# Summing attention probabilities on GpSimd before the row-sum matmuls: diagonal blocks too, and four blocks at a time in the last chunk

## The chip, the cores and the metric

The kernel runs on one core of a Trainium2 chip. The metric is device time in microseconds of that core. Before the change it is 4672.67 us, the median of 3 runs (4665.74 to 4673.44).

## What is computed

The input is 4 batches of 2048 tokens of width 512, all float32. After a layer norm, two branches are computed from the same normalised rows: causal attention with 16 heads of width 32 and rotary positions, and a mixture of 8 experts with 2 chosen per token. The output is `x + attention * silu(moe)`. What matters here is the softmax of the attention:

```python
scores = jnp.einsum('bhqd,bhkd->bhqk', q, k) / np.sqrt(HEAD_DIM).astype(np.float32)
scores = jnp.where(causal[None, None], scores, -jnp.inf)
attn = jax.nn.softmax(scores, axis=-1)
o = jnp.einsum('bhqk,bhkd->bhqd', attn, v)
```

The softmax needs a maximum and a sum over the keys for each query. This text is about how those sums are taken and inverted.

## The kernel before

The program has five stages behind one another: projection, routing, attention, experts, combination. Only attention is changed.

**Tiling.** Attention makes 16 iterations, one per batch and group of four heads (`QUAD`). In an iteration the 2048 queries are four chunks of 512 (`CH`), and the keys are blocks of 128. Chunk c has the key blocks 0 to 4c+3; the first 4c are full, the last four lie on the diagonal, and of the d-th of these only the columns from 128 d on count. One key block of one chunk is a *round*: 4, 8, 12 and 16 rounds in the chunks, 40 in an iteration. I number the rounds of a chunk j0, j1, and so on.

**A round.** The order of every engine is written out by hand: the class `AttentionPlan` (line 630) puts items into (round, slot), and every engine walks through that list and takes the kinds that are its own. In each round TensorE has, by `ORDER = "TSTSTSTS"`, four T (line 1071: transposed scores of one head, keys on partitions, 512 queries as columns) in turn with four S (line 1048: scores with queries on partitions, for the row maxima of a later round, 19 rounds ahead), then V (line 1081: probabilities of the round before times the values, four heads) and at the end of some rounds Z, a group of sum matmuls (line 1101: a matrix of ones times probabilities, for four heads side by side). T goes through three PSUM buffers, S through three others; V adds up in one buffer, Z in one.

**The other engines.** ScalarE takes the exponential of each T into one of 16 slots for probabilities (line 1015), which are four rounds' worth. It may overwrite the slot of four rounds ago when V and whatever else reads it are done: for full blocks the add of the pair, for diagonal blocks the sum matmul. GpSimd (items A, line 913) adds two neighbouring full blocks of the same head, so that one sum matmul serves two blocks; the pairs have eight slots, two pairs' worth for four heads, and a slot is free again after its sum matmul. The sum matmuls of a pair stand three rounds after its second block, those of a diagonal block one round after it, with 512, 384, 256 and 128 columns. VectorE reduces S to row maxima (line 966).

**The end of a chunk.** ScalarE copies the outputs (Co, line 1021) and the sums (Cz, line 1025) out of PSUM, VectorE inverts the sums in four pieces of 128 columns in four rounds (R, line 991), GpSimd multiplies (O, line 920), and SyncE stores the product (U, line 871). GpSimd also scatters one tile of 128 normalised rows to the experts' order every ten rounds (X): it issues the load of the tile (line 925), three rounds later waits for it and issues two scatters (line 936; a third, line 941, in the first tile of an iteration), and five rounds later waits for those. SyncE loads K and V of the next iteration as soon as the last V of the iteration before is done (K, line 740), Q of each chunk (Q, line 749) and the maxima's rows (W, line 865).

The sums' dates and order are in these lines of the plan:

```python
due += [(self.base[c] + 2 * m + 1 + 3, 0, ("pair", c, m)) for m in range(2 * c)]
due += [(self.base[c] + TPC * c + d + 1, 1, ("diag", c, d)) for d in range(TPC)]
...
put(self.base[c] + 2 * m + 2, h + 0.5, "A", p, h)
```

Every wait is on a counter, and an engine that waits lets nothing pass that stands behind it.

## Time and profile before

| | |
|---|---|
| median of 3 runs | 4672.67 us |
| the profiled execution's own time | 4669.02 us |
| its span, first to last instruction | 4667.3 us |
| mean granted TensorE clock | 0.977 |
| TensorE busy with matmuls | 4459.6 us (96%) |
| VectorE, ScalarE, GpSimd busy | 3034.0, 2416.8, 1867.9 us |
| sum matmuls of pairs (line 1101) | 199.9 us, 1536 instructions |
| sum matmuls of diagonal blocks, 512 / 384 / 256 / 128 columns | 69.4 / 53.0 / 39.4 / 25.7 us, 512 each |
| pair adds (line 913) | 961.1 us, 768 |
| reciprocals of the sums (line 991) | 240.3 us, 256 |
| copies of the sums (line 1025) | 39.9 us, 64 |

"Busy" counts the time in which an instruction of that kind was under way. Matmuls are pipelined, so what one of them adds to the time is read from the starts of its neighbours rather than from its own length. PE is TensorE, DVE is VectorE, ACT is ScalarE, POOL is GpSimd, SP is SyncE. The clock is a share of 2.4 GHz; 0.5 is the lower of its two levels. An arrow with a name behind a row says what an engine's idle time ended with.

### The profile page before, as it was taken

Reading aid. Unit: us, or ns where it says so; the run is one execution under the profiler, and the core shown is the slowest. Engines: PE = TensorE matmul, PEld = TensorE weight load, DVE = VectorE, ACT = ScalarE, POOL = GpSimd, SP = SyncE. Lnnn points to the kernel's source line nnn. Section 1 sums busy time; section 2 is a strip of 40 time slices with the busy share of each in tenths; the row PEclk is TensorE's granted clock in tenths of the full one; section 3 lists DMA queues with packets and bytes.
Section 4 is the critical chain, followed back from the end, with each engine's and each line's share of the span. In section 5 each row is a group of like instructions: output and inputs, shape, how many; then the busy total and the mean of one; then the engine's idle time right before and its main releaser. Section 6 shows DMA issues by size and latency. Waiting matters only on the chain. (4 is left out here: it accounts for less than half of the span.)

```text
span 4667.3 us, 94861 instructions
## 1 busy us (share of the span) xinstructions
PE 4459.6 (96%) x28444; PEld 2942.3 (63%) x28444; DVE 3034.0 (65%) x5340; ACT 2416.8 (52%) x4831; POOL 1867.9 (40%) x1752
## 2 busy tenths in 40 slices
PE   7999977999999999999999999979999999999898
PEld 5777753445444454444444444459999999999633
DVE  4555547777776776776777777536666666666465
ACT  2222221555555555555555555556666666666411
POOL 2333342564545654555545556421111111111353
PEclk9999996999999999999999999989999999999899
DMA  4555555224333133432333322147777777777797
GB/s 175 183 184 188 189 174 116 68 70 96 94 94 85 54 89 92 94 87 61 84 94 89 94 72 66 40 165 234 234 236 234 237 235 235 234 236 237 238 333 268
DMA packets 365137, 710.37 MB, mean 152 GB/s; under 512 B 37456, under 2 KB 70352, under 8 KB 358480
## 3 DMA queue, kind: packets, MB, share of 16 engines
q1 hardware_dynamic: 292544, 529.74, 39.4%
q0 software_dynamic: 26880, 88.10, 5.6%
q10 hardware_dynamic: 45456, 89.14, 5.1%
q8 instruction: 157, 2.57, 0.2%
q14 instruction: 100, 0.82, 0.1%
HBM read 495.05 MB, written 210.76 MB: 151 GB/s over the span
## 5 line engine op out<-in xcount | busy, mean ns | idle before, releaser
L966 DVE TENSOR_REDUCE attend_piece_max<-attend_s_psum 128x1 f32<-128x512 f32 (+3 forms) x2560 | 1422.7, 602 | 596.1 <-PE attend_s_psum L1048 579.4
L1015 ACT ACTIVATE attend_probsT<-attend_t_psum 128x512 f32<-128x512 f32 (+3 forms) x2560 | 1269.9, 536 | 1038.0 <-PE attend_t_psum L1071 1001.6
L913 POOL TENSOR_TENSOR attend_prob_pairs<-attend_probsT 128x512 f32<-128x512 f32 x768 | 961.1, 1279 | 531.7 <-ACT attend_probsT L1015 530.9
L1071 PE MATMUL attend_t_psum<-attend_operands_q_rows,attend_operands_k_rows 98*128 98x512 f32 (+3 forms) x2560 | 1054.8, 414 | 11.3 <-issue 7.4
L1048 PE MATMUL attend_s_psum<-attend_operands_k_rows,attend_operands_q_rows 96*128 96x512 f32 (+3 forms) x2560 | 1041.2, 410 | 12.2 <-ACT attend_probsT L1015 10.1
L1194 DVE TENSOR_TENSOR experts_weights_part<-experts_raw,experts_weights_part 128x512 fp32r<-128x512 f32 x876 | 629.8, 751 | 158.9 <-ACT experts_weights_part L1189 141.8
L1071 PEld LDWEIGHTS attend_t_psum<-attend_operands_q_rows,attend_operands_k_rows 98*128 98x128 f32 x2560 | 499.2, 195 | 312.5 <-ACT attend_probsT L1015 183.2
L1216 POOL TENSOR_TENSOR experts_hidden_part<-experts_hidden,experts_hidden_part 128x256 fp32r<-128x256 f32 x288 | 235.4, 817 | 1074.6 <-ACT experts_hidden_part L1258 1074.6
L1081 PE MATMUL attend_o_psum<-attend_probsT,attend_operands_v_blocks 128*32 128x512 f32 (+3 forms) x5120 | 603.5, 543 | 3.3 <-issue 1.7
L1048 PEld LDWEIGHTS attend_s_psum<-attend_operands_k_rows,attend_operands_q_rows 96*128 96x128 f32 x2560 | 511.0, 200 | 73.8 <-DVE attend_piece_max L966 44.5
L1189 ACT ACTIVATE experts_weights_part<-experts_raw 128x512 fp32r<-128x512 f32 x876 | 506.2, 618 | 21.9 <-DMA experts_raw<-in_wg 20.8
L1301 PE MATMUL experts_gate_psum<-experts_xT_part,experts_weights_part 128*128 128x256 f32 x3456 | 467.7, 285 | 1.6 <-DVE experts_xT_part L1205 1.6
L1301 PE MATMUL experts_up_psum<-experts_xT_part,experts_weights_part 128*128 128x256 f32 x3456 | 462.0, 283 | 0.0
L1301 PEld LDWEIGHTS experts_gate_psum<-experts_xT_part,experts_weights_part 128*128 128x128 f32 x3456 | 439.5, 192 | 7.5 <-issue 2.0
L1301 PEld LDWEIGHTS experts_up_psum<-experts_xT_part,experts_weights_part 128*128 128x128 f32 x3456 | 435.8, 192 | 0.0
L1315 PE MATMUL experts_y_psum<-experts_weights_part,experts_hidden_part 128*128 128x512 f32 x1728 | 405.3, 390 | 0.0
L422 PE MATMUL project_qk_half<-project_xT_part,project_w_part 128*128 128x512 f32 x1536 | 375.8, 398 | 0.0
L1315 PEld LDWEIGHTS experts_y_psum<-experts_weights_part,experts_hidden_part 128*128 128x128 f32 x1728 | 319.8, 188 | 63.4
L1232 DVE TENSOR_TENSOR experts_hidden<-experts_up_psum,experts_gate 128x256 f32<-128x256 f32 x288 | 120.0, 417 | 333.3 <-ACT experts_gate L1254 333.3
L422 PEld LDWEIGHTS project_qk_half<-project_xT_part,project_w_part 128*128 128x128 f32 x1536 | 283.8, 188 | 64.6
L1069 PEld LDWEIGHTS attend_t_psum<-attend_operands_maskT,end_operands_identity_bf 128*128 128x128 bf16 x1024 | 99.8, 97 | 292.9 <-issue 174.0
L991 DVE RECIPROCAL attend_z_sum<-attend_z_sum 128x128 f32<-128x128 f32 x256 | 240.3, 941 | 55.8 <-ACT attend_z_sum L1025 55.8
(132 smaller groups left out, 4281.3 us busy)
## 6 DMA issues: line engine op xcount, KB each, us to landing
experts_raw<-in_wg SPq DMA_DIRECT2D x73, 1024.0 KB, 5.2
experts_raw<-in_wu SPq DMA_DIRECT2D x73, 1024.0 KB, 5.2
experts_raw<-in_wd SPq DMA_DIRECT2D x73, 1024.0 KB, 6.2
attend_operands_k_rows<-kT_parts SPq DMA_DIRECT2D x48, 1024.0 KB, 13.0
attend_operands_q_rows<-qT_parts SPq DMA_DIRECT2D x192, 256.0 KB, 4.8
experts_x_rows<-sorted_rows SPq DMA_DIRECT2D x73, 512.0 KB, 7.4
expert_rows<-experts_y_rows ACTq DMA_DIRECT2D x72, 512.0 KB, 7.6
qT_parts<-project_rotated_part SPq DMA_DIRECT2D x128, 256.0 KB
```

Source lines behind the costliest of these rows:

```text
L422: last = nc.tensor.matmul(qkp[2 * (r % 2) + h][:, :], w[w2][:, k, col:col + P], xT[n][a][:, k, :], start=m == 0, stop=m == 3 * KD - 1)
L913: nc.gpsimd.tensor_tensor(pair[:, mine % AR, :], pt[:, a % PR, :], pt[:, b % PR, :], ALU.add)\
L966: nc.vector.tensor_reduce(mx[:, s, h, t, piece:piece + 1], s_ps[i % SU][:, 0:w], AX, ALU.max).then_inc(s_used, 1)
L991: nc.vector.reciprocal(zf[:, n % 2, cols], zf[:, n % 2, cols]).then_inc(inverted, 1)
L1015: nc.scalar.activation(pt[:, i % PR, 0:w], t_ps[i % TR][:, 0:w], ACT.Exp, scale=SCALE)\
L1048: last = nc.tensor.matmul(dst[:, 0:w], qt[c][0:KQ, h, t * P:(t + 1) * P], kt[par][0:KQ, h, piece * CH:piece * CH + w], start=piece < c, st ...
L1071: nc.tensor.matmul(dst[:, 0:CH - off], kt[par][0:KM, k, kb * P:(kb + 1) * P], qt[c][0:KM, k, off:CH], start=not diag, stop=True, skip_grou ...
L1081: last = nc.tensor.matmul(o_ps[h * DH:(h + 1) * DH, off:CH], vt[par][:, kb, h * DH:(h + 1) * DH], pt[:, (n * QUAD + h) % PR, 0:CH - off], ...
L1189: nc.scalar.activation(wp[n][0][:, m, k, :], raw[:, m, k, :], ACT.Copy).then_inc(w_hi, 1)
L1194: nc.vector.tensor_tensor(wp[n][1][:, m, k, :], raw[:, m, k, :], wp[n][0][:, m, k, :].bitcast(f32), ALU.subtract).then_inc(w_lo, 1)
L1301: last = nc.tensor.matmul(dst[:, 0:BLK], wp[n][w2][:, m, k, f * P:(f + 1) * P], xT[n][a][:, k, :], start=s == 0, stop=s == 3 * KD - 1)
L1315: last = nc.tensor.matmul(yps[t][:, :], hp[n][a][:, k, t * P:(t + 1) * P], wp[n][w2][:, 2, k, :], start=k == 0 and s == 0, stop=k == KD - ...
```

## The change

Three things change. The diagonal blocks of a chunk are now added by GpSimd too: of the first diagonal block its first 128 columns go to a sum matmul of their own ("head"); the rest, 384 columns, is added to the second block, and 256 and 128 columns of that sum to the third and fourth, and the result goes through one sum matmul of 384 columns ("tri"). In chunk 3, full blocks are added up four at a time (three adds one after the other into the same slot), in chunks 1 and 2 two at a time as before (`TOGETHER`). The sums are inverted in turned form: VectorE transposes the sum buffer in blocks of 32 by 32, takes the reciprocal of one column per block, and transposes it back, spread over 32 columns. ScalarE's copy of the sums (Cz) goes, and the product O and its store stand one round earlier. The core of the diff:

```diff
+TOGETHER = (2, 2, 2, 4)
...
-            due += [(self.base[c] + 2 * m + 1 + 3, 0, ("pair", c, m)) for m in range(2 * c)]
-            due += [(self.base[c] + TPC * c + d + 1, 1, ("diag", c, d)) for d in range(TPC)]
+            base, tri, size = self.base[c], TPC * c, TOGETHER[c]
+            for kb in range(0, tri, size):
+                group = ("sum", c, kb, size)
+                due.append((base + kb + size + 2, 0, group))
+                adds += [(base + kb + step + 2, group, step) for step in range(size - 1)]
+            due += [(base + tri + (1 if c else 2), 1, ("head", c, tri, 1)),
+                    (base + tri + TPC + 1, 2, ("tri", c, tri, TPC))]
+            adds += [(base + tri + step + 2, ("tri", c, tri, TPC), step) for step in range(TPC - 1)]
...
-                put(self.base[c] + 2 * m + 2, h + 0.5, "A", p, h)
+                put(r, h + 0.5, "A", n, h)
...
-            put(end + 1, 2.5, "Cz", c)
-            for k, (r, slot) in enumerate(((1, 3.55), (2, 3.55), (3, 3.55), (4, 3.55))):
-                put(end + r, slot, "R", c, k)
-            put(end + 5, 3.7, "O", c)
-            put(end + 5, 3.8, "U", c)
+            for k, r in enumerate((2, 3, 3)):
+                put(end + r, 0.05 if k == 0 else 3.55, "R", c, k)
+            put(end + 4, 3.7, "O", c)
+            put(end + 4, 3.8, "U", c)
...
                         pool.wait_ge(t_used, own * NTB + b + 1)
-                        before = mine - AR
-                        if before >= 0:
-                            group = p.groups.index(p.pairs[before // QUAD])
-                            pool.wait_ge(z_done, own * NZ + group + 1)
...
+                        if step == 0:
+                            before = bank_before(rank, AR // QUAD, len(p.summed))
+                            back = own if before >= 0 else own - 1
+                            reached(pool, z_done, back * NZ + p.groups.index(p.summed[before]) + 1)
                         else:
...
+                            earlier = p.adds.index((group, step - 1))
+                            pool.wait_ge(added, own * NA + earlier * QUAD + k + 1)
+                        w = CH if what == "sum" else (TPC - 1 - step) * P
+                        dst = sums_of[:, (rank * QUAD + k) % AR, 0 if what == "sum" else step * P:][:, 0:w]
+                        first = dst if step else pt[:, a % PR, CH - w:CH]
+                        nc.gpsimd.tensor_tensor(dst, first, pt[:, b % PR, 0:w], ALU.add).then_inc(added, 1)
                     elif kind == "O":
                         pool.wait_ge(o_cp, own * CPB + n + 1)
-                        pool.wait_ge(inverted, (own * CPB + n + 1) * 4)
+                        pool.wait_ge(z_back, own * CPB + n + 1)
...
                     elif kind == "R":
-                        dve.wait_ge(z_cp, own * CPB + n + 1)
-                        cols = slice(k * P, (k + 1) * P)
-                        nc.vector.reciprocal(zf[:, n % 2, cols], zf[:, n % 2, cols]).then_inc(inverted, 1)
+                        if k == 0:
+                            dve.wait_ge(z_done, own * NZ + p.groups.index(("tri", n, TPC * n, TPC)) + 1)
+                            nc.vector.transpose(zt[:, :, :].rearrange("p b j -> p (b j)"), z_ps[:, :])\
+                                .then_inc(z_cp, 1)
+                        elif k == 1:
+                            dve.wait_ge(z_cp, own * CPB + n + 1)
+                            nc.vector.reciprocal(zr[:, :], zt[:, :, 0]).then_inc(inverted, 1)
+                        else:
+                            dve.wait_ge(inverted, own * CPB + n + 1)
+
+                            reached(dve, ot_done, own * CPB + n - 1)
+                            nc.vector.transpose(zf[:, n % 2, :].rearrange("p (b j) -> p b j", j=DH),
+                                                zr[:, :].rearrange("p (b o) -> p b o", o=1)
+                                                .to_broadcast([P, CH // DH, DH])).then_inc(z_back, 1)
...
-                        if p.pair_of(r) is None:
-                            reached(act, z_done, back * NZ + p.group_of(r) + 1)
-                        else:
-                            reached(act, paired, back * NA + p.pair_of(r) * QUAD + k + 1)
+                        reached(act, added, back * NA + p.add_of(r) * QUAD + k + 1)
+                        if p.head_of(r) is not None:
+                            reached(act, z_done, back * NZ + p.head_of(r) + 1)
...
-                    elif kind == "Cz":
-                        act.wait_ge(z_done, own * NZ + 1 + max(
-                            g for g, group in enumerate(p.groups) if group[1] == n))
-                        nc.scalar.activation(zf[:, n % 2, :], z_ps[:, :], ACT.Copy).then_inc(z_cp, 1)
...
-                        if what == "pair":
-                            mine = p.pairs.index(p.groups[n]) * QUAD
-                            pe.wait_ge(paired, own * NA + mine + QUAD)
+                        if what != "head":
+                            pe.wait_ge(added, own * NA + (p.add_after(p.groups[n]) + 1) * QUAD)
+                            rank = p.summed.index(p.groups[n])
                         for h in range(QUAD):
-                            if what == "pair":
-                                off, src = 0, pair[:, (mine + h) % AR, :]
+                            if what == "head":
+                                lo, hi, src = 0, P, pt[:, ((p.base[c] + TPC * c) * QUAD + h) % PR, :]
                             else:
-                                off = m * P
-                                src = pt[:, ((p.base[c] + TPC * c + m) * QUAD + h) % PR, :]
+                                lo, hi, src = (0 if what == "sum" else P), CH, sums_of[:, (rank * QUAD + h) % AR, :]
```

`add_of` names the add that reads a block last, `head_of` the head group of a first diagonal block, `add_after` a group's last add.

## Rows read from the trace of the kernel before

**Rows 1.** Windows view, one iteration: busy us and instructions by engine, clock

```profile
core 0: us, PE busy (x) PEld busy (x) DVE busy (x) ACT busy (x) POOL busy (x), PEclk, DMA share, GB/s
1512.00:1655.00 143.00, 142.24 (x997) 70.57 (x995) 105.37 (x195) 83.10 (x171) 77.25 (x70) 1.00 0.31 78
```

**Rows 2.** Timeline of TensorE around chunk 3: start us, length us

```profile
1582.67 0.50 PE L1071 MATMUL attend_t_psum<-attend_operands_q_rows,attend_operands_k_rows 98*128 98x512 f32 x1
...
1594.12 1.07 PE L1081 MATMUL attend_o_psum<-attend_probsT,attend_operands_v_blocks 128*32 128x512 f32 x8
1595.00 1.04 PE L1101 MATMUL attend_z_psum<-attend_prob_pairs,attend_operands_ones 128*32 128x512 f32 x8
1595.97 0.50 PE L1071 MATMUL attend_t_psum<-attend_operands_q_rows,attend_operands_k_rows 98*128 98x512 f32 x1
...
1598.03 1.07 PE L1081 MATMUL attend_o_psum<-attend_probsT,attend_operands_v_blocks 128*32 128x512 f32 x8
1599.03 0.50 PE L1071 MATMUL attend_t_psum<-attend_operands_q_rows,attend_operands_k_rows 98*128 98x512 f32 x1
...
1631.88 1.04 PE L1101 MATMUL attend_z_psum<-attend_prob_pairs,attend_operands_ones 128*32 128x512 f32 x8
...
1656.46 1.06 PE L1081 MATMUL attend_o_psum<-attend_probsT,attend_operands_v_blocks 128*32 128x512 f32 x8
```

**Rows 3.** Timeline of GpSimd in the same iteration

```profile
1514.66 10.00 POOL L913 TENSOR_TENSOR attend_prob_pairs<-attend_probsT 128x512 f32<-128x512 f32 x8
...
1583.98 4.99 POOL L913 TENSOR_TENSOR attend_prob_pairs<-attend_probsT 128x512 f32<-128x512 f32 x4 [14.16 <-ACT attend_probsT L1015]
...
1597.26 1.29 POOL L913 TENSOR_TENSOR attend_prob_pairs<-attend_probsT 128x512 f32<-128x512 f32 x1 [0.31 <-ACT attend_probsT L1015]
...
1599.24 3.76 POOL L913 TENSOR_TENSOR attend_prob_pairs<-attend_probsT 128x512 f32<-128x512 f32 x3
1604.51 5.00 POOL L913 TENSOR_TENSOR attend_prob_pairs<-attend_probsT 128x512 f32<-128x512 f32 x4 [1.51 <-ACT attend_probsT L1015]
...
1612.05 5.00 POOL L913 TENSOR_TENSOR attend_prob_pairs<-attend_probsT 128x512 f32<-128x512 f32 x4
```

**Rows 4.** Timeline of TensorE: gaps ahead of an instruction, in brackets

```profile
1494.16 0.42 PE L1071 MATMUL attend_t_psum<-attend_operands_q_rows,attend_operands_k_rows 98*128 98x384 f32 x1 [1.47 <-issue]
...
4451.61 44.40 PE L1450 MATMUL combine_s_psum<-combine_wo,combine_attn_chunk 128*128 128x512 f32 x96 [3.44 <-DMA combine_x_chunk<-in_x]
```

**Rows 5.** Windows view behind such gaps (columns as in rows 1)

```profile
1494.00:1501.30 7.30, 7.14 (x31) 3.11 (x30) 3.09 (x5) 2.94 (x6) 0.00 (x0) 0.53 1.02 215
...
4451.61:4457.21 5.60, 5.60 (x7) 2.42 (x8) 4.42 (x8) 2.52 (x4) 2.15 (x3) 0.52 1.01 331
...
4501.50:4505.00 3.50, 3.50 (x5) 1.35 (x4) 2.37 (x4) 2.52 (x4) 0.40 (x2) 0.53 1.03 356
```

**Rows 6.** Instructions of two GpSimd lines: min/median/max ns

```profile
L1216 POOL TENSOR_TENSOR experts_hidden_part<-experts_hidden,experts_hidden_part x288: 737/856/866, 3101.2 to 4378.2; 128x256 fp32r<-128x256 f32 x144
...
L913 POOL TENSOR_TENSOR attend_prob_pairs<-attend_probsT x768: 1255/1280/1317, 795.6 to 3052.4; 128x512 f32<-128x512 f32 x192
```

**Rows 7.** Timeline of GpSimd, last chunk of the last iteration

```profile
3017.64 4.97 POOL L913 TENSOR_TENSOR attend_prob_pairs<-attend_probsT 128x512 f32<-128x512 f32 x4 [10.97 <-ACT attend_probsT L1015]
...
3067.65 1.26 POOL L920 TENSOR_TENSOR attend_attn_out<-attend_o_sum,attend_z_sum 128x512 f32<-128x512 f32 x1 [14.01 <-issue]
```

**Rows 8.** Groups of instructions, two of VectorE: busy us, mean ns, idle before

```profile
L966 DVE TENSOR_REDUCE attend_piece_max<-attend_s_psum 128x1 f32<-128x512 f32 x1792 | 1111.7, 681 | 379.0 <-PE attend_s_psum L1048 376.2
...
L991 DVE RECIPROCAL attend_z_sum<-attend_z_sum 128x128 f32<-128x128 f32 x256 | 240.3, 941 | 55.8 <-ACT attend_z_sum L1025 55.8
```

**Rows 9.** DMA view: issues, KB each, median us to landing

```profile
attend_operands_k_rows<-kT_parts SPq DMA_DIRECT2D x48, 1024.0 KB, 13.0
...
attend_xn_tile<-xn_rows POOLq DMA_DIRECT2D x64, 256.0 KB, 3.1
...
combine_first_choice<-expert_rows,combine_row_index POOLq DMA_INDIRECT x64, 5.8
```

More of the change, by code:

```diff
@@ L659, in __init__ @@
         self.NZ = len(self.groups)
-        self.pairs = [g for g in self.groups if g[0] == "pair"]
-        self.NA = len(self.pairs) * QUAD
+        adds.sort(key=lambda g: g[0])
+        self.adds = [g[1:] for g in adds]
+        self.NA = len(self.adds) * QUAD
+        self.summed = [g for g in self.groups if g[0] != "head"]
         at = {}
@@ L681, in __init__ @@
             put(r, 5, "Z", n)
-        for p, (_, c, m) in enumerate(self.pairs):
+        for n, (r, _, _) in enumerate(adds):
             for h in range(QUAD):
-                put(self.base[c] + 2 * m + 2, h + 0.5, "A", p, h)
+                put(r, h + 0.5, "A", n, h)
         for c in range(CPB):
@@ L704, in part, with add_of, head_of, add_after @@
         return [item for item in self.body if item[1] in kept]
-    def group_of(self, r):
+    def add_of(self, r):
         c, kb = self.rounds[r]
-        full = kb < TPC * c
-        return self.groups.index(("pair", c, kb // 2) if full else ("diag", c, kb - TPC * c))
-    def pair_of(self, r):
+        group = next(g for g in self.summed if g[1] == c and g[2] <= kb < g[2] + g[3])
+        return self.adds.index((group, max(0, kb - group[2] - 1)))
+    def head_of(self, r):
         c, kb = self.rounds[r]
-        return self.pairs.index(("pair", c, kb // 2)) if kb < TPC * c else None
+        return self.groups.index(("head", c, kb, 1)) if kb == TPC * c else None
+    def add_after(self, group):
+        return max(n for n, (g, _) in enumerate(self.adds) if g == group)
 class AttentionOperands:
@@ L1086, in run @@
                     elif kind == "Z":
-                        what, c, m = p.groups[n]
+                        what, c, _, _ = p.groups[n]
                         first = n == 0 or p.groups[n - 1][1] != c
@@ L1091, in run @@
                             reached(pe, z_cp, own * CPB + c)
[L1092 to L1094 removed]
+                        if what != "head":
+                            pe.wait_ge(added, own * NA + (p.add_after(p.groups[n]) + 1) * QUAD)
+                            rank = p.summed.index(p.groups[n])
                         for h in range(QUAD):
[L1096 to L1102 removed]
+                            if what == "head":
+                                lo, hi, src = 0, P, pt[:, ((p.base[c] + TPC * c) * QUAD + h) % PR, :]
+                            else:
+                                lo, hi, src = (0 if what == "sum" else P), CH, sums_of[:, (rank * QUAD + h) % AR, :]
+                            last = nc.tensor.matmul(z_ps[h * DH:(h + 1) * DH, lo:hi], ones[:, :],
+                                                    src[:, 0:hi - lo], start=first, stop=final,
                                                     skip_group_check=True)
```

26 lines of the change are left out of this document (12 added, 14 removed).

## The prediction, made before the changed kernel was run

> **What bounds the kernel now.** I first read the attention stage in one steady iteration (there are 16, one for each batch and group of four heads). The windows view shows TensorE busy for 142.2 of 143 us at full clock, VectorE for 105, ScalarE for 83, GpSimd for 77 [rows 1]. So TensorE's instruction order is the time here, and a matmul taken out of it is worth what it occupies. GpSimd is second in question only because the change gives it work; 77 us is what it has to start from. Second, TensorE's timeline around a few rounds of chunk 3 prices a sum matmul and dates the rounds [rows 2]. Third, GpSimd's timeline in the same chunk prices its adds and what stands between them [rows 3]. I count rounds of chunk 3 as j0 to j15.
>
> **Taken from TensorE.** From a V group to the next T it is 1.00 us without a sum group behind it (1598.03 to 1599.03) and 1.85 us with one of 512 columns (1594.12 to 1595.97) [rows 2]. So a sum group costs 0.85 us, and by columns 0.64, 0.43 and 0.21 us for 384, 256 and 128. Diagonal blocks: 512+384+256+128 columns become 128 (head) and 384 (added triangle), which saves 768 columns, 1.28 us per chunk. Chunk 3: six pairs become three groups of four, 3 x 0.85 = 2.56 us. An iteration saves 4 x 1.28 + 2.56 = 7.68 us; 16 of them would be 123 us if nothing took its place.
>
> **Given to GpSimd: the groups of four.** A 512-column add is followed by the next after 1.245 us (eight in 10.00 us, the last lasting 1.28), and the first starts 1.31 us after the T of its second block (1582.67, 1583.98) [rows 2, 3]. In chunk 3, blocks 0 to 11 need 3 x 3 steps x 4 heads = 36 adds, against 24 before: 35 x 1.245 + 1.28 = 44.9 us. In program order three things stand between them: the product O of chunk 2 (priced like an add, 1.24 us), the issue of an xn tile (from the end of the add ahead of it, 1597.26 + 1.29, to 1599.24: 0.69 us) and its two scatters (from 1604.51 + 5.00 to 1612.05: 2.5 us) [rows 3]. The chain is 49.3 us, and GpSimd is never ahead of it after the first add. The last group's sum matmul stands at the end of j14, and TensorE waits there for all four heads. Before, it got from the T of j1 to that point in 1631.88 - 1582.67 = 49.2 us [rows 2]. After, pairs are gone from j4, j8 and j12 (-2.56), the 512-column diagonal of j13 is 128 wide (-0.64), and chunk 2's triangle is added in j1 (+0.64): 46.65 us. GpSimd arrives at 1.31 + 49.3 + 0.1 for the signal (an estimate) = 50.7. **TensorE stands still for 4.0 us in every iteration.** A part of this, about 1.2 us, shows up ahead of it, in j14 itself: ScalarE may not write block 14 before the adds of block 10 have read that slot, so T waits for its PSUM buffer; what is left at the sum matmul is a gap of some 2.7 us. The buffers cannot hold it off: four rounds of probabilities and two groups of sums are all there is.
>
> **What the gap does to the clock.** Gaps of 1.47 us in attention and 3.44 us in the last stage were each followed by TensorE at its lower level, 1.2 of 2.4 GHz [rows 4]. Three stretches right behind such gaps show granted clocks of 0.53, 0.52 and 0.53 over 7.3, 5.6 and 3.5 us [rows 5]; the lost full-speed time, length times one minus the clock, is 3.4, 2.7 and 1.6 us. My gap lies between the two kinds, so I take the middle one, 2.7 us, with 1.6 and 3.4 as ends. TensorE is the bound after the gap, so this is paid in full.
>
> **The triangle.** Three adds per head of 384, 256 and 128 columns. A 256-column GpSimd instruction (a subtract of the experts' stage) took 737 to 866 ns; the 512-column adds of attention keep to 1255 to 1317, so nothing there disturbs them, and I take the shortest of the 256-column ones [rows 6]. On the straight line through 737 and 1280 the three take 1.01, 0.74 and 0.47 us; less 0.03 of overlap each, that is 8.5 us for four heads. Ends: 7.7 (by columns alone) and 9.9 (through the median, 856). The Trainium skill, GPSIMD Engine Reference, section Specifications, says that GpSimd contends with VectorE instructions of two SBUF inputs. By that rule the longer ones would be those that met the experts' two-input subtracts, and 737 the price in attention, whose reductions read one PSUM operand; if the rule did not hold and the median were the undisturbed price, it would be 9.9 us. The trace agrees with it as far as the narrow spread of the adds goes. Either way it is hidden: after the last four-group GpSimd needs 8.5 (9.9) us for chunk 3's triangle, and TensorE reaches that sum two rounds on, 9.7 us later, 12.4 with the slow clock (three rounds, less the diagonal matmuls taken out). If that cover went, each us would cost 16.
>
> Chunk 0 is the narrow place behind it, since its rounds are few. Counted from the end of chunk 3's last four-group, GpSimd does 8.5 (triangle), 0.7 (xn issue), 8.5 (chunk 0's triangle) and 2.5 + 1.3 (scatters; three in this tile) = 21.5 us. TensorE comes to chunk 0's triangle after 1656.46 + 0.88 - 1631.88 = 25.5 us, less 3.4 for matmuls removed, plus 0.85 for the two added, plus 2.7 for the clock [rows 2]: 25.6. Hidden, with 4.1 us over. Chunks 1 and 2 carry 5.0 us of adds per two rounds of 6 to 7 us: GpSimd has caught up there before chunk 3 begins.
>
> **The last iteration** has no score matmuls beside its chunk 3, so its rounds are shorter and GpSimd decides to the end. Its first add was at 3017.64, its O at 3067.65 [rows 7]. After: 3017.6 + 49.3 = 3066.9; triangle 8.5, sum matmul 0.8, inversion 1.7 (two 512-wide passes at VectorE's 0.68 and a small one [rows 8]), O at 3078. So it ends 10.5 us later than before, counted from its own start.
>
> **Edits that I cost at nothing.** VectorE loses four reciprocals of 0.94 us per chunk and gets two transposes and a small reciprocal (same rows). No row shows a 512-wide transpose; between nothing and the 3.76 us removed there is no loss, and the nearest 512-wide row is the reduction, 0.68, so about 1.6 us. Cover: VectorE is idle 38 us in 143 and three PSUM buffers stand between it and TensorE; without them it would be at most 0.7 us per chunk. Its first step now waits for the sum matmul itself, and reductions queue behind it; those are of the same round, which TensorE has not begun. ScalarE loses a copy of 512 columns per chunk and waits for the adds in place of sum matmuls (counted above). O and its store go one round earlier; on GpSimd O still follows the triangle's adds of the next chunk, and on SyncE the maxima's loads behind that store have seven rounds to spare. The number of DMAs is unchanged.
>
> **The sum,** against the profiled execution's own time, 4669.0 us (3.7 below the median of the runs shown): -(15 x 7.68) - 3.84 for the last iteration's chunks 0 to 2 = -119; +15 x 4.0 = +60; +15 x 2.7 = +40.5; +10.5 for the last chunk. That is -8, so 4661 us; with the clock's ends 4645 to 4672.
>
> **Rivals.**
> - *The clock stays up.* Then the 40.5 us are not paid: about 4621 us. The Trainium skill, TensorE: Matmul & The Clock Gate, section "Why this matters for your kernels", warns of gaps longer than the one I expect, which speaks for this. Against it: shorter gaps were followed by the low level in the rows above, and these I follow. 0.14.
> - *GpSimd keeps up.* The four-groups hide wholly and all is kept: 4669 - 123 + 3 = about 4550. It needs adds under 1.15 us apart; nothing in the trace shows one below 1.24. 0.06.
> - *Slower: chunk 0's triangle becomes a second stall.* GpSimd, late now, issues the xn tile when the next iteration's K and V loads go out; before, it was idle and issued it rounds earlier. The scatters wait for that tile in order, with chunk 0's adds behind them. It decides from a landing of about 10 us (the 4.1 us of reserve, and 5.8 until GpSimd gets there). An undisturbed tile lands in 3.1 us, a gather beside the last stage's loads in 5.8, K itself in 13.0 [rows 9]. At 13 us the stall is 3 us and a second fall of the clock 2.7: 15 x 5.7 = 86, 4747 us; from 11 us on about 4680. The gather is nearest in kind (GpSimd's queue), so 0.15.
> - That sums of four are simply not what is executed is excluded: the order is written out in full.
>
> **Chances.** Forecast 0.45; about 0.2% (9.3 us) is what a measurement of this kernel can tell from no change, and of the forecast's own span 0.20 lies beyond that and 0.25 within. The two faster rivals add 0.20, the slower one 0.15. The remaining 0.20 is for small waits not seen here, 0.10 within and 0.10 slower. Faster 0.40, same 0.35, slower 0.25. The range goes from 4615 (takes in the full clock, leaves out the 4550) to 4730 (most of the second stall). The likeliest case alone is 4645 to 4672.
>
> **What would show it.** Right: adds in chunk 3 without idle time on GpSimd; a wait of TensorE on the adds of 2 to 4 us once per iteration at the sum matmul of j14; granted clock near 0.5 behind it; iterations of about 142 us. Wrong: no wait there (adds quicker or started earlier), a wait at chunk 0's triangle, a full clock behind the gap, or VectorE named as the releaser of TensorE.

## The result, and the profile after

The changed kernel takes **4833.9 us** (median, 4829.5 to 4837.8) against 4673.1 us for the kernel before on the same chip: a ratio of 1.036, with a 95% interval of 1.0347 to 1.0373. It is slower by 161 us; 4661 us was forecast, and the range ended at 4730. The profiled execution took 4833.4 us, with a span of 4831.7. Part 1 of its page, busy time by engine:

```profile
PE 4420.3 (91%) x27036; PEld 2929.1 (61%) x27036; DVE 3135.7 (65%) x5276; ACT 2389.3 (49%) x4767; POOL 2631.5 (54%) x2712
```

TensorE has 1408 matmuls fewer than before (28444, busy 4459.6 us), as the diff says, but lost only 39 us of busy time, though the matmuls taken out were priced at 123: what remains ran more slowly. And it stands still 9% of the span where it was 4%. The windows view by iteration, from one chunk-0 copy of the output sum to the next (columns as in [rows 1]):

```profile
1553.30:1708.10 154.80, 140.69 (x905) 69.79 (x904) 112.07 (x188) 80.83 (x165) 124.87 (x131) 0.93 0.32 79
1708.10:1860.50 152.40, 138.29 (x905) 68.91 (x904) 111.84 (x188) 80.59 (x165) 124.83 (x131) 0.94 0.31 78
```

The kernel before has 142.24 of 143 busy at a clock of 1.00 [rows 1]; here some 14 us of each iteration are gaps, and the granted clock is 0.93. GpSimd went from 77 to 125 us, which is the work that the change gives it. But VectorE also grew, from 105 to 112, although four reciprocals of 0.94 us per chunk left it and the two transposes and the small reciprocal that came take 1.7 together. Its line rows (count, min/median/max ns) of before show two short steps on the row maxima, 16 columns each, that had never lasted over 176 ns:

```profile
L979 DVE TENSOR_SCALAR attend_neg_max_parts<-attend_row_max x64: 174/174/176, 739.8 to 3004.3; 128x16 fp32r<-128x16 f32 x64
...
L981 DVE SCALAR_TENSOR_TENSOR attend_neg_max_parts<-attend_row_max,attend_neg_max_parts x64: 174/175/176, 740.0 to 3004.5; 128x16 fp32r<-128x16 f32 x64
```

The same two after, with mean ns in the view of groups (busy us, mean ns, idle before):

```profile
L1004 DVE SCALAR_TENSOR_TENSOR attend_neg_max_parts<-attend_row_max,attend_neg_max_parts 128x16 fp32r<-128x16 f32 x64 | 125.8, 1966 | 2.2
L1002 DVE TENSOR_SCALAR attend_neg_max_parts<-attend_row_max 128x16 fp32r<-128x16 f32 x64 | 103.4, 1616 | 2.2
```

The waits view between 800 and 3200 us (waited us, times, longest) shows what TensorE stands behind: it waits for the maxima of line 989, which queue behind these steps on VectorE, and hardly at all for GpSimd's sums.

```profile
PE attend_s_psum L1077 <- DVE attend_piece_max L989: 210.3, 37, 8.9
POOL attend_prob_sums L937 <- PE attend_z_psum L1129: 94.1, 15, 12.7
PEld attend_z_psum L1129 <- POOL attend_prob_sums L937: 10.0, 42, 0.3
```

The timeline shows the two places where this happens in every iteration (start us, length us; VectorE, GpSimd and TensorE of each together). The first six rows are in the middle of chunk 3; those from 1698.21 on are in chunk 0 and chunk 1 of the next iteration:

```profile
1658.58 5.70 DVE L1002 TENSOR_SCALAR attend_neg_max_parts<-attend_row_max 128x16 fp32r<-128x16 f32 x1
1664.32 0.17 DVE L1004 SCALAR_TENSOR_TENSOR attend_neg_max_parts<-attend_row_max,attend_neg_max_parts 128x16 fp32r<-128x16 f32 x1
...
1654.37 9.88 POOL L937 TENSOR_TENSOR attend_prob_sums<-attend_prob_sums,attend_probsT 128x512 f32<-128x512 f32 x8
1664.41 1.04 POOL L959 DMA_INDIRECT sorted_rows<-attend_xn_tile,attend_row_index  x1 [0.16 <-issue]
...
1660.05 0.39 PE L1100 MATMUL attend_t_psum<-attend_operands_q_rows,attend_operands_k_rows 98*128 98x512 f32 x1
1665.46 0.80 PE L1077 MATMUL attend_s_psum<-attend_operands_k_rows,attend_operands_q_rows 96*128 96x512 f32 x1 [5.02 <-DVE attend_piece_max L989]
...
1698.21 3.91 POOL L937 TENSOR_TENSOR attend_prob_sums<-attend_probsT 128x384 f32<-128x384 f32 x4 [6.08 <-PE attend_z_psum L1129]
...
1706.59 3.75 POOL L937 TENSOR_TENSOR attend_prob_sums<-attend_prob_sums,attend_probsT 128x256 f32<-128x256 f32 x7
1710.31 1.25 POOL L943 TENSOR_TENSOR attend_attn_out<-attend_o_sum,attend_z_inverse 128x512 f32<-128x512 f32 x1
1711.53 4.90 POOL L937 TENSOR_TENSOR attend_prob_sums<-attend_probsT 128x512 f32<-128x512 f32 x4
...
1708.11 8.37 DVE L1004 SCALAR_TENSOR_TENSOR attend_neg_max_parts<-attend_row_max,attend_neg_max_parts 128x16 fp32r<-128x16 f32 x1
...
1717.44 0.80 PE L1077 MATMUL attend_s_psum<-attend_operands_k_rows,attend_operands_q_rows 96*128 96x512 f32 x1 [8.93 <-DVE attend_piece_max L989]
```

The step of 5.70 us ends at 1664.28, and GpSimd's run of adds at 1664.25. The step of 8.37 us, in chunk 1's first round, ends at 1716.48, and the adds at 1716.43. A step that needs 0.17 us lasts until GpSimd's back-to-back adds stop; the reductions queue behind it, and TensorE runs out of score buffers. Sixteen steps of line 1002 and fourteen of line 1004 last over 5 us, all others at most 0.3. The second place has a helper: chunk 0's triangle (from 1698.21) starts 6.08 us late, because it waits for a sums slot that chunk 3's triangle held (13 groups over two slots), and so runs into chunk 1.

What follows the gaps is the second half of the loss. The windows view around them:

```profile
1660.40:1665.40 5.00, 0.04 (x1) 0.00 (x0) 4.86 (x5) 0.73 (x2) 4.84 (x5) 0.87 0.01 3
1665.40:1670.00 4.60, 4.54 (x14) 2.08 (x15) 2.49 (x5) 0.86 (x2) 4.27 (x5) 0.50 0.33 117
1670.00:1675.00 5.00, 5.00 (x22) 1.67 (x20) 2.08 (x3) 1.52 (x3) 5.00 (x5) 0.57 0.00 0
...
1717.40:1722.00 4.60, 4.56 (x19) 1.49 (x20) 2.33 (x4) 0.00 (x0) 0.00 (x0) 0.50 0.83 179
1722.00:1727.00 5.00, 5.00 (x28) 2.90 (x30) 4.15 (x8) 3.84 (x8) 0.97 (x1) 0.99 0.01 1
```

TensorE is busy throughout these windows but at 1.2 in place of 2.4 GHz: 4.6 x 0.50 + 5.0 x 0.43 = 4.5 us lost behind the first gap, 2.3 behind the second. With the gaps themselves that is 5.0 + 8.9 + 4.5 + 2.3 = 20.7 us in an iteration. The iteration of 154.8 us agrees: it is 12.5 longer than the 142.3 that most iterations before took, and 7.68 us of matmuls were to go from it, 20.2 together.

### The profile page after: what moved, and what is told of

It reads as the page before. It is cut to its first block and busy times, and to the rows that moved or that the text cites. A ratio compares the mean times of both kernels' runs of the same rounds, so it can differ in the third digit from the quotient of the medians.

```text
span 4831.7 us, 94991 instructions
## 1 busy us (share of the span) xinstructions
PE 4420.3 (91%) x27036; PEld 2929.1 (61%) x27036; DVE 3135.7 (65%) x5276; ACT 2389.3 (49%) x4767; POOL 2631.5 (54%) x2712
## 5 line engine op out<-in xcount | busy, mean ns | idle before, releaser
L1077 PE MATMUL attend_s_psum<-attend_operands_k_rows,attend_operands_q_rows 96*128 96x512 f32 (+3 forms) x2560 | 1062.8, 419 | 212.9 <-DVE attend_piece_max L989 211.6
L937 POOL TENSOR_TENSOR attend_prob_sums<-attend_probsT 128x512 f32<-128x512 f32 (+1 forms) x832 | 969.5, 1193 | 465.3 <-ACT attend_probsT L1048 370.5
L1100 PE MATMUL attend_t_psum<-attend_operands_q_rows,attend_operands_k_rows 98*128 98x512 f32 (+3 forms) x2560 | 1077.0, 423 | 3.2 <-ACT attend_probsT L1048 3.1
L937 POOL TENSOR_TENSOR attend_prob_sums<-attend_prob_sums,attend_probsT 128x512 f32<-128x512 f32 (+2 forms) x896 | 762.9, 883 | 3.7 <-ACT attend_probsT L1048 3.3
L1100 PEld LDWEIGHTS attend_t_psum<-attend_operands_q_rows,attend_operands_k_rows 98*128 98x128 f32 x2560 | 512.4, 201 | 329.6 <-ACT attend_probsT L1048 161.5
L1077 PEld LDWEIGHTS attend_s_psum<-attend_operands_k_rows,attend_operands_q_rows 96*128 96x128 f32 x2560 | 525.5, 205 | 273.7 <-DVE attend_piece_max L989 240.7
L1110 PE MATMUL attend_o_psum<-attend_probsT,attend_operands_v_blocks 128*32 128x512 f32 (+3 forms) x5120 | 636.3, 570 | 4.3 <-issue 2.1
L312 POOL TENSOR_TENSOR project_rotated<-project_rope_products 128x512 f32<-128x512 f32 x64 | 82.8, 1294 | 370.4 <-DVE project_rope_products L288 283.5
```

Source lines behind the costliest of these rows:

```text
L937: nc.gpsimd.tensor_tensor(dst, first, pt[:, b % PR, 0:w], ALU.add).then_inc(added, 1)
L1077: last = nc.tensor.matmul(dst[:, 0:w], qt[c][0:KQ, h, t * P:(t + 1) * P], kt[par][0:KQ, h, piece * CH:piece * CH + w], start=piece < c, st ...
L1100: nc.tensor.matmul(dst[:, 0:CH - off], kt[par][0:KM, k, kb * P:(kb + 1) * P], qt[c][0:KM, k, off:CH], start=not diag, stop=True, skip_grou ...
L1110: last = nc.tensor.matmul(o_ps[h * DH:(h + 1) * DH, off:CH], vt[par][:, kb, h * DH:(h + 1) * DH], pt[:, (n * QUAD + h) % PR, 0:CH - off], ...
```

## The experiments

Two theories at first. **P**: VectorE's two steps cannot run while GpSimd adds, and wait for a pause. **Q**: VectorE is late because its new transpose waits for the sum matmul. Later runs take the change apart, and ask how long such a wait is. Each timed ratio below, and each difference in us, is to the kernel before, run on the same chip.

**e1_reduce_form: the two steps in another form.** The changed kernel; the maxima are written beside the two results, and both steps become reductions over slices of one SBUF tensor:

```diff
...
-                        nc.vector.tensor_scalar(high, top, -1.0, None, ALU.mult).then_inc(m_hi, 1)
+                        nc.vector.tensor_reduce(high, mneg[:, s, 2:3, :, :].bitcast(f32)
+                                                .rearrange("p a h t -> p h t a"), AX, ALU.max, negate=True)\
+                            .then_inc(m_hi, 1)
                         dve.wait_ge(m_hi, done)
-                        nc.vector.scalar_tensor_tensor(out=low, in0=top, scalar=-1.0, in1=high.bitcast(f32),
-                                                       op0=ALU.mult, op1=ALU.subtract).then_inc(m_lo, 1)
+                        with nc.allow_low_precision(reason="low part of a split"):
+                            nc.vector.tensor_reduce(low, mneg[:, s, 0:3:2, :, :].bitcast(f32)
+                                                    .rearrange("p a h t -> p h t a"), AX, ALU.add, negate=True)\
+                                .then_inc(m_lo, 1)
...
```

> The changed kernel with one edit: the two short steps on the row maxima (16 columns; before this a multiplication by -1 and a multiply-subtract of two SBUF tensors) are written as negated reductions, which read one SBUF tensor. Theory P (VectorE's two steps wait for a pause in GpSimd's back-to-back adds): each takes about 0.2 us instead of up to 8.4, TensorE's 210 us of waiting for score maxima go, the granted clock returns to 0.97 or more, and the time falls from 4834 to between 4600 and 4700 us; if my forecast of GpSimd's lateness in chunk 3 was right, a wait of TensorE on the adds of up to 4 us per iteration then shows at the sum matmul of round j14, and the time is near 4661. Rival Q (VectorE is late because its new transpose waits for the sum matmul with the reductions queued behind it, 86 us): no change, 4834 us.

Measured: 4726.1 us, 1.0130 (1.0113 to 1.0147). The steps are short again (groups view):

```profile
L1005 DVE TENSOR_REDUCE attend_neg_max_parts<-attend_neg_max_parts 128x16 fp32r<-128x32 f32 x64 | 11.9, 187 | 2.2
L1000 DVE TENSOR_REDUCE attend_neg_max_parts<-attend_neg_max_parts 128x16 fp32r<-128x16 f32 x64 | 10.9, 170 | 2.2
```

Sixty of the 128 steps run while GpSimd adds or multiplies, and none takes over 189 ns. TensorE's waits for VectorE fall from 210.3 to 11.9 us: the changed kernel was 160.8 us above the kernel before and this one is 60.1, so the form of two instructions of 0.17 us is worth 101 us. The Trainium skill, SBUF — State Buffer, section Who interferes with whom, says that a VectorE instruction with two SBUF inputs, and tensor_scalar in its two-port modes, contend with GpSimd, while a reduction on trn2 does not; these rows agree, though they do not show in which mode the tensor_scalar ran. Now the stall that was forecast comes out from behind the other one. Timeline of e1, TensorE at the end of j14, then GpSimd:

```profile
1641.27 0.85 PE L1112 MATMUL attend_o_psum<-attend_probsT,attend_operands_v_blocks 128*32 128x384 f32 x8
1645.51 1.94 PE L1131 MATMUL attend_z_psum<-attend_prob_sums,attend_operands_ones 128*32 128x512 f32 x8 [3.38 <-POOL attend_prob_sums L936]
...
1596.30 4.99 POOL L936 TENSOR_TENSOR attend_prob_sums<-attend_probsT 128x512 f32<-128x512 f32 x4 [1.83 <-ACT attend_probsT L1050]
...
1635.57 9.88 POOL L936 TENSOR_TENSOR attend_prob_sums<-attend_prob_sums,attend_probsT 128x512 f32<-128x512 f32 x8
1645.42 3.86 POOL L936 TENSOR_TENSOR attend_prob_sums<-attend_probsT 128x384 f32<-128x384 f32 x4
```

GpSimd's chain runs from 1596.30 to 1645.42, 49.1 us with no pause over 0.3, and TensorE stands 3.38 us for its last sum. The windows view behind that gap:

```profile
1641.00:1645.50 4.50, 1.12 (x11) 0.30 (x10) 0.73 (x2) 0.41 (x2) 4.50 (x5) 0.83 0.02 4
1645.50:1650.00 4.50, 4.50 (x18) 1.91 (x19) 1.37 (x2) 0.83 (x3) 4.50 (x6) 0.50 0.00 0
1650.00:1655.00 5.00, 5.00 (x21) 2.41 (x20) 2.72 (x5) 1.47 (x3) 4.53 (x10) 0.50 0.60 130
1655.00:1660.00 5.00, 5.00 (x25) 2.73 (x23) 2.53 (x5) 2.66 (x5) 0.00 (x0) 0.50 0.69 168
1660.00:1665.00 5.00, 5.00 (x25) 1.78 (x24) 1.35 (x4) 0.98 (x2) 0.16 (x1) 0.55 1.03 203
1665.00:1670.00 5.00, 5.00 (x47) 2.81 (x45) 4.54 (x8) 2.65 (x8) 4.85 (x6) 1.00 1.01 206
```

The lower level lasts nearly 20 us: (4.5 + 5 + 5) x 0.50 + 5 x 0.45 = 9.5 us of full-speed time, where the forecast had 2.7.

**e2_pairs_only: no groups of four.** `TOGETHER = (2, 2, 2, 4)` becomes `(2, 2, 2, 2)`.

> The changed kernel with groups of two in chunk 3 too; the row maxima's steps as in the changed kernel. P: chunk 3's adds leave GpSimd pauses again, and with 16 groups in place of 13 chunk 0's triangle no longer shares its slots with chunk 3's, so that both long waits of VectorE shrink to under 3 us: 4590 to 4660 us. Q: the transposes and their wait stay, so over 4750 us.

Measured: 4692.2 us, 1.0058 (1.0041 to 1.0075). That missed the expectation: GpSimd has pauses in chunk 3 now, and the wait there is gone, but the one at chunk 1's first round stays, since chunk 0's triangle, the product O and chunk 1's first pairs still run together. Timeline of e2 (run of adds, step, gap):

```profile
1515.20 1.27 POOL L943 TENSOR_TENSOR attend_attn_out<-attend_o_sum,attend_z_inverse 128x512 f32<-128x512 f32 x1
1516.44 4.90 POOL L937 TENSOR_TENSOR attend_prob_sums<-attend_probsT 128x512 f32<-128x512 f32 x4
...
1515.65 5.73 DVE L1002 TENSOR_SCALAR attend_neg_max_parts<-attend_row_max 128x16 fp32r<-128x16 f32 x1
...
1522.56 0.79 PE L1077 MATMUL attend_s_psum<-attend_operands_k_rows,attend_operands_q_rows 96*128 96x512 f32 x1 [6.20 <-DVE attend_piece_max L989]
```

**e3_reduce_pairs: both edits.**

> The changed kernel with the two short VectorE steps in the form that reads one SBUF tensor, and with sums of two blocks in every chunk, so only the diagonal blocks are new for GpSimd. Theory P (VectorE's two steps wait for GpSimd's adds; groups of four make GpSimd late in chunk 3; nothing else costs): both costs are gone, and what stays is the four times 1.28 us that the diagonal blocks take from TensorE, 82 us in 16 iterations: 4575 to 4610 us, two steps at 0.2 us, TensorE never waiting over 1.5 us for GpSimd at a sum matmul. Rival Q (the turned inversion or the late triangle of chunk 0 costs by itself): 4640 us or more, with a wait of TensorE at chunk 0's triangle or a gap behind the inversion.

Measured: **4570.9 us**, 0.9789 (0.9772 to 0.9805): faster than both kernels, just below the range expected. Windows by iteration, and TensorE's waits:

```profile
1617.50:1754.70 137.20, 136.34 (x930) 68.16 (x929) 98.09 (x189) 80.44 (x166) 110.64 (x119) 1.00 0.35 88
```

```profile
PE attend_s_psum L1079 <- DVE attend_piece_max L988: 12.5, 29, 0.7
...
PE attend_z_psum L1131 <- POOL attend_prob_sums L936: 1.8, 1, 1.8
```

The clock is 1.00, and the iteration is 137.1 us against 142.3 in the undisturbed ones of before: 5.2, for the 4 x 1.28 = 5.12 us of matmuls taken out. That is 83 of the 99.5 us. The rest is that seven of the first fifteen iterations of before took 143.3 to 147.9 us, and nearly all of e3's took 137.1. In each of these seven TensorE has one gap of 0.9 to 1.8 us that waits for nothing the profile shows; the one of 1494.16 in [rows 4] is among them, and behind three of the seven the clock is low, as there [rows 5]. The first six, in every second iteration, are in t1 and in each kernel with spare adds too, and in none with the added diagonal blocks (the changed kernel, e1 to e4). Why they go there is not shown, and the forecast had no term for it. From e3 (-99.5) to e1 (+60.1) it is 160 us: so much the groups of four cost, net.

**e4_reduce_3banks: a third slot for the sums.** e1 with `PR, AR, SU, TR = 16, 12, 3, 3` (8 before), so that chunk 0's triangle should not wait for chunk 3's.

> The changed kernel with the two steps in the one-tensor form and with three slots for the groups' sums in place of two, so chunk 0's triangle does not wait for the sum matmul of chunk 3's triangle. If that wait is what still holds the kernel with two slots at 4726 us: 4660 to 4690. If the stall at j14 and the low clock behind it hold it: 4710 to 4730, with the wait of about 3.4 us at j14 unchanged and GpSimd merely done earlier with chunk 0.

Measured: 4723.4 us, 1.0113 (1.0096 to 1.0129), the same as e1 within the intervals. The edit missed its aim: the kernel has 13 groups, and the 13th falls on the first slot with three slots as with two, so GpSimd still waits 10.4 us there. The gap at j14 is 3.36 us, as in e1. What that wait for a slot costs was not measured by itself.

**t1_turned_only: the inversion alone.** The kernel before with the two transposes and the small reciprocal in place of ScalarE's copy and the four reciprocals (the diff's kind R, its waits, and O two rounds earlier); all adds and sum matmuls as before.

> The kernel before with the turned inversion of the sums alone (two transposes and a small reciprocal in place of a copy and four reciprocals, and the product two rounds earlier); the adds and the sum matmuls stay as they were. If these edits cost nothing, as the prediction has it: within 10 us of the kernel before, 4660 to 4680 us. If VectorE's new wait for the sum matmul holds up the maxima behind it: 4685 us or more, with TensorE waiting for VectorE's maxima in the round after a chunk's end.

Measured: 4675.1 us, 1.0012 (1.0000 to 1.0023). Undisturbed iterations take 142.6 us against 142.3. e1 had kept the inversion and its waits, and TensorE's waits for VectorE were gone there. So theory Q falls: VectorE's wait for the sum matmul is no cause of the 161 us.

**f1 and f2: the contention in the kernel before.** Four spare adds of zeros, which nothing reads, on GpSimd at chunk 1's first round, where its steps come; f2 has the steps in the form of e1 as well.

```diff
+        put(self.base[1], 0.05, "F", 0)
...
+                    elif kind == "F":
+                        pool.wait_ge(t_used, own * NTB + p.base[1] * QUAD + 1)
+                        for j in range(4):
+                            nc.gpsimd.tensor_tensor(spare[:, j, :], zero[:, :], zero[:, :], ALU.add)
```

> The kernel before, with four more adds of 512 columns on GpSimd in each iteration, into a spare tile that nothing reads, at the first round of chunk 1, just ahead of the adds of pairs that stand there; nothing else is changed. GpSimd has 65 us to spare per iteration. P: VectorE's step on chunk 2's maxima, which falls into that run, waits 7 to 12 us for its end, TensorE stands still for 5 to 10 us and its clock falls: 4673 + 15 x (8 to 13) = 4790 to 4870 us. Q: VectorE has no transposes and no wait on the sum matmul here, so no change, within 10 us of 4673.

> The same kernel with the four spare adds, and the row maxima's two steps as negated reductions. P: the steps no longer wait, within 15 us of 4673. If something else in the spare adds costs time (their writes, a later pair add), it stays above 4700 us.

Measured: f1 4709.4 us, 1.0098 (1.0081 to 1.0115); f2 4668.5 us, 1.0003 (0.9994 to 1.0013). So idle GpSimd time filled with adds that nobody needs costs 43 us, and costs nothing once the two steps are reductions. But f1 missed the size: its steps waited 0.6 and 1.0 us (longest 714 and 966 ns), about one add of 1.01 us each, and not a run.

**What sets the length of the wait.** f3 to f7 put eight spare adds of two tensors at that place, one property at a time: f3 `zero + zeros` without semaphores, f4 each waiting for the one before, f5 each raising a semaphore, f6 in place, f7 each raising and each waiting for semaphores raised long ago.

> The kernel before, with eight spare adds of 512 columns that nothing reads, from two different SBUF tensors, run back to back on GpSimd without semaphores between them, from the first round of chunk 1 in every iteration, where VectorE's two short steps fall into them. If a step waits until the whole run of adds ends: a wait of 3 to 7 us each iteration, 4760 to 4860 us. If it waits at most for the add that is under way: two waits of at most 1.3 us each, 4690 to 4740 us, with each step's end at the border of an add.

> The same eight spare adds, but each waits for the semaphore that the one before it raises, as the chained adds of the change do. If the semaphores make the difference between one add and a whole run, it is the run without them that is cheap (4690 to 4740 us) and this one dear (4760 to 4860 us), or the other way round, since a wait for a semaphore leaves a pause between the adds; if they make none, both take the same time within 15 us.

> The kernel before, with the eight spare adds back to back as in the run without semaphores (4722 us), but each raises a semaphore when it ends, as the change's adds do; nothing waits for it. If raising a semaphore is what keeps VectorE out between two adds: a wait of 4 to 8 us in every iteration, 4760 to 4860 us. If not: one wait of at most 1.3 us at a time, 4690 to 4740 us.

> The same eight spare adds without semaphores, but in place: each adds a tensor to its own destination, as the second and third steps of the change's groups do. If adding in place keeps VectorE out between adds: 4760 to 4860 us. If not: 4690 to 4740 us, waits of at most 1.3 us that end at the border of an add.

> The same eight spare adds, each raising a semaphore and each waiting for two that were raised long ago, the form of the change's adds apart from their tiles. If waits already met are what keeps VectorE out: 4760 to 4860 us, with one of the two steps at 4 to 8 us. If it is something else in the change's adds (their tiles, or adding in place): 4690 to 4740 us.

Measured: 4722.3 (4699 to 4743), 4689.5, 4705.7, 4707.9 and 4714.1 us (4697 to 4734). No step lasts over 1.22 us in any of the five traces, and in f4, where the chain leaves pauses (eight adds take 10.82 us, not 9.9), none over 0.33. What f4 still costs, 19 us, is TensorE's wait for the delayed pair adds (19.9 us in its waits view). So neither semaphores nor adding in place make a step wait for a whole run in these traces. The times of f3 and f7 spread over 44 and 38 us and one execution of each was traced, so longer waits in the others are not excluded. Two further runs, two executions each: k1 begins twelve adds of zeros two rounds earlier; k2 is f7 with one input taken from a tile of probabilities, as in the change.

> The kernel before with twelve spare adds that each wait and raise as the change's do, but begun two rounds earlier, so that GpSimd has been adding without a pause for 6 to 9 us when VectorE's two steps come. If VectorE is let in between two adds only early in a run: a step of 4 us or more in this run, most of what is left of it, and TensorE waiting for VectorE in every iteration. If the length of the run behind it does not matter: steps of at most 1.3 us again.

> The kernel before with the eight spare adds at the place of the earlier runs, waiting and raising, but one input is a tile of probabilities that ScalarE writes, as in the change. If the tiles are what keeps VectorE out: a step of 4 us or more. If not: steps of at most 1.3 us.

Measured: 4800.2 us, 1.0288 (1.0258 to 1.0318), and 4824.1 us, 1.0339 (1.0264 to 1.0414). Both bring the whole run back, and most of the change's loss, in a kernel that still does all of its own work as before: steps of 5.8 us in k1 and 7.3 us in k2. TensorE waits for the maxima again, in k1 and then in k2, and not for sums that the spare adds delay:

```profile
PE attend_s_psum L1062 <- DVE attend_piece_max L980: 102.7, 16, 8.4
...
PE attend_s_psum L1059 <- DVE attend_piece_max L977: 119.6, 16, 8.0
```

Three last runs, one execution each, shift the adds of f7 and k2 by a short add ahead of them.

> The run with eight waiting and raising adds of zeros, with one add of 128 columns ahead of them, which moves the borders between the adds by some 0.45 us against VectorE's steps. If the moment at which the step comes decides: a step of 4 us or more is possible here although the tiles are zeros. If the tile decides: at most 1.3 us as before.

> The same with a lead of 256 columns, some 0.7 us: if the moment decides, another wait than with the 128-column lead, from nothing to the whole run; if the tile decides, at most 1.3 us.

> The run whose adds read a tile of probabilities, with the lead of 128 columns. If the tile decides: a step that waits to the end of the run again, some 6 to 8 us. If the moment decides: the same wait as with zeros and the same lead.

Measured: 4706.9, 4720.0 and 4799.1 us. Timeline of p1 (zeros, one meeting), then of p3 (probabilities, two meetings):

```profile
1231.87 9.91 POOL L927 TENSOR_TENSOR attend_spare<-attend_zero_rows,attend_more_zeros 128x512 f32<-128x512 f32 x8
...
1233.89 0.53 DVE L992 TENSOR_SCALAR attend_neg_max_parts<-attend_row_max 128x16 fp32r<-128x16 f32 x1
1234.45 1.22 DVE L994 SCALAR_TENSOR_TENSOR attend_neg_max_parts<-attend_row_max,attend_neg_max_parts 128x16 fp32r<-128x16 f32 x1
```

```profile
1248.64 9.89 POOL L927 TENSOR_TENSOR attend_spare<-attend_probsT,attend_more_zeros 128x512 f32<-128x512 f32 x8
...
1250.66 0.55 DVE L992 TENSOR_SCALAR attend_neg_max_parts<-attend_row_max 128x16 fp32r<-128x16 f32 x1
1251.25 7.32 DVE L994 SCALAR_TENSOR_TENSOR attend_neg_max_parts<-attend_row_max,attend_neg_max_parts 128x16 fp32r<-128x16 f32 x1
...
1708.25 9.99 POOL L927 TENSOR_TENSOR attend_spare<-attend_probsT,attend_more_zeros 128x512 f32<-128x512 f32 x8
...
1710.86 1.21 DVE L994 SCALAR_TENSOR_TENSOR attend_neg_max_parts<-attend_row_max,attend_neg_max_parts 128x16 fp32r<-128x16 f32 x1
```

In all three, the steps come 2.02 and 2.6 us into the run, and the first gets in at the next border between two adds (0.53 and 0.55 us). With zeros the second gets in one border later, in all 16 meetings of p1. With probabilities it waits to the run's end (1258.53) in 11 of p3's 16 meetings, and in the other five it too gets in one border later (1.21 us), though it comes at the same moment of the run; in k2 it is 15 and one. Moving the adds of zeros against the steps, by 0.36 us (p1) or 0.63 (p2, whose steps take 0.80 and 1.21), changed nothing in that. So the tile that GpSimd reads matters at this place: 26 of 32 meetings last to the run's end with probabilities, and none of 96 with zeros (the traces of f3, f5 to f7, p1, p2). But it does not decide alone, as the other six of the 32 show, and k1's adds read zeros and held a step for what was left of their run in every iteration. **What lets VectorE in at one border and not at the next stays open.**

## Why the prediction was wrong

- **Taken from TensorE: right.** 5.12 us per iteration for the diagonal blocks, 5.2 in e3. The 2.56 us of chunk 3 were not measured alone. The 16 us that e3 gains beyond the diagonals, with the gaps of before gone, were in no term.
- **Edits costed at nothing: the step that failed.** The inversion does cost little (t1: +7 us; in the changed kernel the transposes take 717 and 712 ns against the 0.7 us taken). But "VectorE is idle 38 us in 143" looked at how much VectorE had to do, and not at what GpSimd's new adds do to what it does. The rule on two SBUF inputs was in the text, weighed only for the price of a 256-column add, and dismissed for attention because "reductions read one PSUM operand". The two steps between the reductions, 22 us of VectorE's 3034, read SBUF; nobody had asked about them. In the kernel before none of the 128 steps met an add: in the iteration of [rows 3] the four adds of 1604.51 end at 1609.51 and the steps come at 1609.94 and 1610.15, beside a scatter. So its rows could not price the meeting, and the step should have been bounded from both sides; with a run of eight adds, 10.00 us [rows 3], met once in each of 15 iterations as the upper bound, that is 150 us on top of 4661, and the range would have reached to 4811, still 23 us short. What the runs showed in place of nothing: gaps of 5.0 and 8.9 us and 6.8 us lost to the low clock behind them in every iteration; without the steps' waits the kernel is 101 us faster (e1).
- **GpSimd's chain in chunk 3: right in size, hidden in the result.** Forecast 49.3 us, 49.1 in e1. Of the stall of 4.0 us, 1.2 was expected in j14 itself and 2.7 at the sum matmul; e1 has 3.4, all of it at the sum matmul. In the changed kernel itself it does not appear, since TensorE, held up for 5.0 us in mid-chunk, comes later to that sum.
- **The clock after the gap: mis-sized by 3.5 times.** 2.7 us forecast, ends 1.6 and 3.4; 9.5 measured in e1. The price was taken from stretches behind other gaps, and the length of the low stretch did not carry over; what sets it stays open. With e3's 137.1 us less 2.56, plus 3.4 and 9.5, an iteration is 147.4 us; e1's took 146.8. So even without VectorE's waits the change was a loss of 1.3%: its groups of four save 2.56 us and cost 12.9.
- **The triangle: price right, its start missed.** 8.5 us forecast; in e1 it is 3.86 + 3.19 + 1.27 = 8.3, and hidden. The "4.1 us over" at chunk 0 counted work and not the sums slot: GpSimd stood 6.1 us (10.3 in e1) for it. TensorE does not wait there, but in the changed kernel the late triangle is part of the run that holds VectorE's step in chunk 1.
- **The last iteration: right.** -3.84 and +10.5 make +6.7 (the terms listed for the 10.5 add up to 10.3); from chunk 0's to chunk 3's copy e1 takes 120.5 us against 113.6, +6.9. The changed kernel takes 130.1, with the long steps in it.
- **Rivals.** The clock did not stay up, and GpSimd did not keep up (both in e1). The slower one, a second stall for the xn tile, is not what happened: the time went to VectorE, which the text named only among the signs of being wrong. The runs split the 161 us into -99.5 (e3, diagonals and the gaps gone), +160 (e1 less e3, groups of four with the clock) and +101 (the two steps beside groups of four). These are differences along one chain of runs, so they add up by construction; beside sums of two the same two steps cost 126 (e2 less e3).

## What to carry to other kernels

Work given to an engine that is idle is priced by its own chain and also by whom it locks out: list every instruction, however short, that can now run beside it, with the places of its operands, and ask what queues behind it. A short instruction ahead of the bound engine's producer deserves a form that is not locked out; here two reductions, together with sums of two, turned a loss of 161 us into a gain of 99. A cost that the kernel before cannot show, because two things never meet there, needs an upper bound as long as the whole run of instructions that can be met, not one of them.

## What the runs showed of the hardware that was not expected

- Two VectorE steps of 16 columns and 0.17 us lasted 5.7 and 8.4 us beside GpSimd's adds of 1.25 us. The Trainium skill, SBUF — State Buffer, section Who interferes with whom, has the loser blocked for the whole instruction of the other; f3 and f5 to f7 agree (1.2 us), but the changed kernel, e2, k1, k2 and 11 of 16 meetings in p3 do not: there the step waited through several adds, to the end of the run. The measurement decides. A pause of GpSimd of 0.15 to 0.17 us was enough to end the wait (k1, and chunk 3 of the changed kernel).
- The low clock does not grow with the gap ahead of it: about 20 us behind 3.4 us of standing still (e1), under 10 behind 5.0 and under 5 behind 8.9 (the changed kernel). Why is open.
